# Test-time-training layer: 64-column stationary operands, weight sums held once, the bias product moved

### What is the reference?

```python
def _ln_fused_l2_bwd(x, target, gamma, beta):
    D = x.shape[-1]
    mu = x.mean(-1, keepdims=True)
    std = jnp.sqrt(x.var(-1, keepdims=True) + EPS)
    xh = (x - mu) / std
    gxh = (gamma * xh + beta - target) * gamma
    return (D * gxh - gxh.sum(-1, keepdims=True) - xh * (gxh * xh).sum(-1, keepdims=True)) / (D * std)
...
    def step(carry, x):
        W1_s, b1_s = carry
        xq, xk, xv, eta_mb = x
        Z1 = xk @ W1_s + b1_s
        grad = _ln_fused_l2_bwd(Z1, xv - xk, ln_w, ln_b)
        Attn1 = jnp.tril(xq @ xk.swapaxes(-1, -2))
        b1_bar = b1_s - jnp.tril(eta_mb) @ grad
        Z1_bar = xq @ W1_s - eta_mb * Attn1 @ grad + b1_bar
        last_eta = eta_mb[:, :, -1, :, None]
        W1_new = W1_s - (last_eta * xk).swapaxes(-1, -2) @ grad
        b1_new = b1_s - jnp.sum(last_eta * grad, axis=-2, keepdims=True)
        out = xq + _ln(Z1_bar, ln_w, ln_b)
        return ((W1_new, b1_new), out)
...
    _, ys = jax.lax.scan(step, init, xs)
...
    out = _ln(out, post_norm_weight, post_norm_bias)
    return out @ o_w.T
```

### Which lines change?

- `loss`, `update` and `outputs_of_w` take stationary operands of 64 columns in place of 128, two matmuls for each one before, which write partitions 0 to 63 and 64 to 127. Each half serves one group of 8 heads.
- The weight sums in PSUM hold each group once (`[P, NB * TD]`, 32 columns in place of 64 with zero blocks). `w_now` reads them twice under the mask; `w_wide` is made from the sums in PSUM by one instruction of 256 elements in place of two, and `outputs_of_w` takes `q_wide` as its moving operand.
- Z has two banks. The bias enters Z ahead of the weights' products: `bias_base` adds the bias of one step earlier during the outputs, and `bias_last` adds the last step's part from g and `same_head_w`, between `update` and `loss`. The bias sum (`update_bias`) runs after `loss`, and ScalarE copies it after its root.
- `wq` has three slots, and GpSimd's `q_wide` waits for the outputs that last read its slot.
- The target's gain and the removal of its mean are put into the projection's weights (`w_target`, `beta_target`), made by VectorE ahead of the projections; the per-tile subtraction `less_beta` is gone. The sequence that computes g is left as it was, but for the bank that it reads.

```diff
@@ -1824,24 +1824,28 @@
...
-        w_start = sb("t2_w_start", [P, NB, TG, TD])
+        w_start = sb("t2_w_start", [P, NB, TD])
+        same_head_w = sb("t2_same_head_w", [P, 8, MB])
+        w_target = sb("t2_w_target", [P, DC, D])
+        target_mean = sb("t2_target_mean", [P, DC, TH])
+        beta_target = sb("t2_beta_target", [P, D])
+        beta_mean = sb("t2_beta_mean", [P, TH])
-        less_beta = sb("t2_less_beta", [P, 2, D])
-        wq = sb("t2_wq", [P, 2, NB, WQ])
+        wq = sb("t2_wq", [P, 3, NB, WQ])
-        w_wide = sb("t2_w_wide", [P, 2, NGRP, 8, TD])
+        w_wide = sb("t2_w_wide", [P, 2, NB, 8, TD])
@@ -1937,9 +1942,9 @@
-        Z_BANK, W_BANK, B_BANK, ROW_BANK, OUT_BANK = 0, 1, 2, 4, 6
-        z_and_qk = ps[:, Z_BANK, 0:NB * WQ].rearrange("p (a k) -> p a k", a=NB)
-        z_of = z_and_qk[:, :, 0:TG * TD]
+        Z_BANKS, W_BANK, B_BANK, ROW_BANK, OUT_BANK = (0, 3), 1, 2, 4, 6
+        z_and_qk = [ps[:, k, 0:NB * WQ].rearrange("p (a k) -> p a k", a=NB) for k in Z_BANKS]
+        z_of = [z[:, :, 0:TG * TD] for z in z_and_qk]
@@ -2004,8 +2009,10 @@
                         pool.wait_ge(z_done, m - 1)
                     for b, at in enumerate(tokens(m)):
                         spread(k_wide[:, p, b * DC:(b + 1) * DC], kT[:, :, at], con["row_head"][:, :], 8).then_inc(k_ready, 1)
+                    if m >= 3:
+                        pool.wait_ge(out_done, m - 2)
                     for b, at in enumerate(tokens(m)):
-                        spread(q_wide[:, p, b * DC:(b + 1) * DC, :].rearrange("p a (g t) -> p a g t", g=TG), qT[:, :, at],
+                        spread(q_wide[:, m % 3, b * DC:(b + 1) * DC, :].rearrange("p a (g t) -> p a g t", g=TG), qT[:, :, at],
                                con["row_group"][:, 0::TD], TG).then_inc(q_ready, 1)
 
                     if m % SPAN == 0:
@@ -2025,19 +2032,20 @@
...
-                pe.wait_ge(w_diff, 1)
+                pe.wait_ge(w_diff, 6)
                 for i, t in enumerate(tile_order):
-                        pe.wait_ge(less_ready, i - 1)
+                        pe.wait_ge(c_staged, i - 1)
                     for k, cols in enumerate((slice(0, D), slice(D, 2 * D), slice(2 * D, 2 * D + TH))):
                         for c in range(DC):
-                                           w_tok[:, c, cols], start=c == 0, stop=c == DC - 1)
+                                           w_target[:, c, :] if k == 1 else w_tok[:, c, cols], start=c == 0,
+                                           stop=c == DC - 1)
-                pe.wait_ge(less_ready, NT)
+                pe.wait_ge(c_staged, NT)
                 for i in range(2 * PROJ):
@@ -2050,41 +2058,65 @@
 
                 pe.wait_ge(proj_ready, 2 * PROJ)
                 pe.wait_ge(start_ready, 2)
-                pe.matmul(ps[:, W_BANK, 0:NGRP * TD], ident[:, :], w_start[:, :, :, :].rearrange("p a g e -> p (a g e)"),
-                          start=True, stop=False, skip_group_check=True)
+                pe.matmul(ps[:, W_BANK, 0:NB * TD], ident[:, :], w_start[:, :, :].rearrange("p a e -> p (a e)"),
+                          start=True, stop=False, skip_group_check=True).then_inc(upd_done, 1)
                 pe.matmul(ps[0:8, B_BANK, 0:NGRP * TD], ident[0:8, 0:8], b_start[:, :, :, :].rearrange("p b g e -> p (b g e)"),
-                          start=True, stop=False, skip_group_check=True).then_inc(upd_done, 1)
+                          start=True, stop=False, skip_group_check=True).then_inc(b_upd_done, 1)
                 pe.wait_ge(consts, 4)
 
+                HALF = P // 2
+
+                def bias_base(m):
+
+                    pe.wait_ge(b_ready, max(m, 1))
+                    if m >= 2:
+                        pe.wait_ge(Zc_ready, TG * (m - 1))
+                        pe.wait_ge(mix_ready, TG * (m - 1))
+                    for k in range(2):
+                        at = slice(k * HALF, (k + 1) * HALF)
+                        mm = pe.matmul(z_of[m % 2][at], con["head_tok"][:, at],
+                                       b_now[:, max(m - 1, 0) % 2, :].rearrange("h (a k) -> h a k", a=NB), start=True,
+                                       stop=False, skip_group_check=True)
+                    mm.then_inc(base_done, 1)
+
+                def bias_last(m):
+
+                    for k in range(2):
+                        at = slice(k * HALF, (k + 1) * HALF)
+                        pe.matmul(z_of[m % 2][at], same_head_w[:, k * 4:(k + 1) * 4, :].rearrange("p h t -> p (h t)"),
+                                  g[:, (m - 1) % 2, :, :].rearrange("p (a g) e -> p a (g e)", g=TG), start=False,
+                                  stop=False, skip_group_check=True)
+
                 def loss(m):
 
-                    p = m % 2
                     pe.wait_ge(k_ready, B * (m + 1))
+                    pe.wait_ge(q_ready, B * (m + 1))
                     pe.wait_ge(w_ready, m + 1)
-                    if m >= 1:
-                        pe.wait_ge(Zc_ready, TG * m)
-                        pe.wait_ge(mix_ready, TG * m)
-                    pe.wait_ge(q_ready, B * (m + 1))
                     for a in range(NB):
-                        pe.matmul(ps[:, Z_BANK, a * WQ:(a + 1) * WQ], k_wide[:, p, a].rearrange("p h t -> p (h t)"),
-                                  wq[:, p, a, :], start=a == 0, stop=False, skip_group_check=True)
-                    pe.wait_ge(b_ready, m + 1)
-                    pe.matmul(z_of, con["head_tok"][:, :], b_now[:, p, :].rearrange("h (a k) -> h a k", a=NB), start=False,
-                              stop=True, skip_group_check=True).then_inc(z_done, 1)
+                        for k in range(2):
+                            mm = pe.matmul(ps[k * HALF:(k + 1) * HALF, Z_BANKS[m % 2], a * WQ:(a + 1) * WQ],
+                                           k_wide[:, m % 2, a, k * 4:(k + 1) * 4].rearrange("p h t -> p (h t)"),
+                                           wq[:, m % 3, a, :], start=False, stop=a == NB - 1, skip_group_check=True)
+                    mm.then_inc(z_done, 1)
 
                 def update(m):
 
                     p = m % 2
                     pe.wait_ge(ktok_ready, B * (m + 1))
+                    pe.wait_ge(wwide_ready, m + 1)
                     pe.wait_ge(g_ready, m + 1)
+                    for a in range(NB):
+                        for k in range(TG):
+                            mm = pe.matmul(ps[k * HALF:(k + 1) * HALF, W_BANK, a * TD:(a + 1) * TD],
+                                           k_tok[:, p, a, k * HALF:(k + 1) * HALF], g[:, p, a * TG + k, :], start=False,
+                                           stop=m == STEPS2 - 1, skip_group_check=True)
+                    mm.then_inc(upd_done, 1)
+
+                def update_bias(m):
+
                     pe.wait_ge(b_ready, m + 1)
-                    for a in range(NB):
-                        w2 = TG * TD
-                        pe.matmul(ps[:, W_BANK, a * w2:(a + 1) * w2], k_tok[:, p, a, :],
-                                  g[:, p, a * TG:(a + 1) * TG, :].rearrange("p g e -> p (g e)"), start=False,
-                                  stop=m == STEPS2 - 1, skip_group_check=True)
-                    pe.matmul(ps[0:8, B_BANK, 0:NGRP * TD], head_w[:, :], g[:, p, :, :].rearrange("p g e -> p (g e)"),
-                              start=False, stop=m == STEPS2 - 1, skip_group_check=True).then_inc(upd_done, 1)
+                    pe.matmul(ps[0:8, B_BANK, 0:NGRP * TD], head_w[:, :], g[:, m % 2, :, :].rearrange("p g e -> p (g e)"),
+                              start=False, stop=m == STEPS2 - 3, skip_group_check=True).then_inc(b_upd_done, 1)
 
                 def outputs_of_g(m):
 
@@ -2106,22 +2138,28 @@
                 def outputs_of_w(m):
 
                     p = m % 2
-                    pe.wait_ge(wwide_ready, TG * (m + 1))
-                    for b, tok in enumerate(tokens(m)):
-                        for c in range(DC):
-                            a = b * DC + c
-                            at = a * (MB + 1)
-                            mm = pe.matmul(ps[:, OUT_BANK + p, at:at + MB],
-                                           w_wide[:, p, a * TG:(a + 1) * TG].rearrange("p g h e -> p (g h e)"),
-                                           qT[:, c, tok], start=False, stop=a == NB - 1, skip_group_check=True)
+                    pe.wait_ge(wwide_ready, m + 1)
+                    for a in range(NB):
+                        at = a * (MB + 1)
+                        for k in range(TG):
+                            mm = pe.matmul(ps[k * HALF:(k + 1) * HALF, OUT_BANK + p, at:at + MB],
+                                           w_wide[:, p, a].rearrange("p h e -> p (h e)"),
+                                           q_wide[:, m % 3, a, k * MB:(k + 1) * MB], start=False, stop=a == NB - 1,
+                                           skip_group_check=True)
                     mm.then_inc(out_done, 1)
 
+                bias_base(0)
```

(92 more changed lines are left out.)

### Where does the old version spend its time?

How to read it: one execution, slowest core, us unless ns; L and a number is a source line. 1 busy time by engine, 2 the same in 40 slices (tenths; PEclk the granted TensorE clock), 3 DMA queues, 4 the chain that set the end, 5 groups by cost and what they waited for, 6 DMA issues and landing times. The chain is left out here.

```text
span 2685.0 us, 34509 instructions
## 1 busy us (share of the span) xinstructions
PE 2070.5 (77%) x12323; PEld 1500.9 (56%) x12323; DVE 1419.9 (53%) x3566; ACT 657.0 (24%) x1193; POOL 732.5 (27%) x1009
## 2 busy tenths in 40 slices
PE   5699999879935566389787888888865988975653
PEld 2344445657722565356657777777744654754542
DVE  4477764412246999933336666666677024245222
ACT  3255564212215223221111000000022221214221
POOL 4211110130050666212004333333300000006884
PEclk9799999889977999889895555555567995557897
DMA  3602200623220222100170000000001000045866
GB/s 107 133 2 49 49 2 1 224 102 108 61 76 26 71 71 79 40 0 1 40 120 1 1 1 1 1 1 1 1 0 34 0 10 0 1 118 141 185 107 149
DMA packets 113155, 141.93 MB, mean 53 GB/s; under 512 B 36663, under 2 KB 93532, under 8 KB 112988
## 3 DMA queue, kind: packets, MB, share of 16 engines
q1 hardware_dynamic: 95452, 110.36, 15.0%
q0 software_dynamic: 15360, 27.28, 5.1%
q10 hardware_dynamic: 2176, 2.10, 0.2%
HBM read 96.66 MB, written 43.02 MB: 52 GB/s over the span
## 5 line engine op out<-in xcount | busy, mean ns | idle before, releaser
L708 DVE TENSOR_REDUCE a_negmax<-ps 128x1 f32<-128x512 f32 (+3 forms) x384 | 207.3, 556 | 80.6 <-PE ps L539 37.0
L1359 POOL TENSOR_TENSOR s_drive<-s_size,s_b_wide 128x1024 f32<-128x1024 f32 x64 | 150.7, 2355 | 139.0 <-DVE s_h L1514 71.6
L674 ACT ACTIVATE a_prob<-ps 128x1024 f32<-128x1024 f32 (+1 forms) x192 | 155.2, 810 | 107.8 <-PE ps L569 69.3
L1414 PE MATMUL ps<-ident,s_part 128*128 128x128 f32 x1024 | 129.1, 280 | 65.8 <-DVE s_part L1522 65.8
L1414 PEld LDWEIGHTS ps<-ident,s_part 128*128 128x128 f32 x1024 | 123.0, 193 | 76.2 <-DVE s_part L1522 71.7
L2083 PE MATMUL ps<-t_g,t_k_tok 128*128 128x16 f32 x512 | 119.1, 373 | 58.1 <-issue 58.1
L2017 POOL TENSOR_TENSOR t_k_tok<-t_packed,t_head_w 128x256 f32<-128x256 f32 x128 | 88.5, 712 | 254.4 <-PE ps L2086 254.4
L97 PE MATMUL ps<-ident,xn 128*128 128x128 f32 x256 | 52.5, 372 | 128.8 <-DVE xn L84 127.2
L2083 PEld LDWEIGHTS ps<-t_g,t_k_tok 128*128 128x128 f32 x512 | 114.0, 328 | 63.2 <-issue 63.2
L1514 DVE TENSOR_TENSOR_SCAN s_h<-ps,s_drive 128x1024 f32<-128x1024 f32 x64 | 146.6, 2290 | 2.6 <-POOL s_drive L1359 2.6
L2069 PE MATMUL ps<-t_wq,t_k_wide 128*128 128x48 f32 x512 | 121.7, 412 | 24.6 <-issue 22.9
(11 more groups left out here) (455 smaller groups left out, 4316.9 us busy)
## 6 DMA issues: line engine op xcount, KB each, us to landing
s_b_wide<-s_b_rows SPq DMA_DIRECT2D x32, 512.0 KB, 3.7
m_w_gu<-L_ffn_gate_up SPq DMA_DIRECT2D x64, 192.0 KB, 3.4
a_parts<-a_part SPq DMA_DIRECT2D x48, 128.0 KB, 2.0
a_q_stack<-a_parts SPq DMA_DIRECT2D x96, 64.0 KB, 2.9
a_k_stack<-a_parts SPq DMA_DIRECT2D x96, 64.0 KB, 3.0
m_w_d<-L_ffn_down SPq DMA_DIRECT2D x64, 96.0 KB, 3.8
m_w<-L_ffn_w13T SPq DMA_DIRECT2D x2, 2728.0 KB
m_xe_rows<-m_zeros SPq DMA_DIRECT2D x13, 384.0 KB, 5.7
```

Source lines behind the costliest of these rows:

```text
L674: act.activation(prob[:, s % 2, i % 2 * 2:i % 2 * 2 + 2, q0:CH], ps[:, bank:bank + 2, q0:CH], ACT.Exp).then_inc(exp_ready, 1)
L708: dve.tensor_reduce(negmax[:, g % 2, r, h, i:i + 1], ps[:, PIECE_BANK + every % 2, 0:w], AX.X, ALU.max, negate=True).then_inc(max_ready, 1)
L1359: pool.tensor_tensor(drive[:, s % 2, :], dtx[:, c, span(i)], b_wide[:, i % WIDE, :], ALU.mult).then_inc(drive_ready, 1)
L1414: mm = pe.matmul(y_at(t, s % DC), part[:, s % 2, t * P:(t + 1) * P], ident[:, :], start=False, stop=s % PER_B >= PER_B - DC, skip_group_ch ...
```

### What were the times without the change?

| | before |
|---|---|
| median of three runs | 2679.89 us |
| the profiled execution's own time | 2686.67 us |
| its span in the profile | 2685.0 us |
| TensorE (PE) busy | 2070.5 us (77%) |
| TensorE weight loads (PEld) busy | 1500.9 us (56%) |
| VectorE (DVE) busy | 1419.9 us (53%) |
| ScalarE (ACT) busy | 657.0 us (24%) |
| GpSimd (POOL) busy | 732.5 us (27%) |
| stretch of the 64 steps | about 1419 to 1968 us |

### Faster or slower?

Run time went down by 6.0%.

| | before | after |
|---|---|---|
| median | 2680.51 us (4 runs) | 2518.21 us (4 runs, 2516.97 to 2520.88) |
| ratio, 95% interval | | 0.9395 (0.9378 to 0.9411) |
| span of the profiled execution | 2685.0 us | 2515.2 us |
| g of step 1 to g of step 64 | 1417.3 to 1965.1 us | 1418.5 to 1801.1 us |
| one round of the loop (that stretch / 63) | 8.70 us | 6.07 us |

The kernel became 162.3 us faster. The loop alone is 165.2 us shorter (547.8 against 382.6 us).

What follows compares the result with a forecast made beforehand. It took one serial chain of 8.69 us a round in the 64-step loop as the bound; about 2.1 us saved a step gave minus 134 us, preparation plus 3, hence 2548 us, range 2510 to 2582.

Steps and rivals of the forecast that it cites:

- main mechanism: In the loop's serial chain: 64-column passes in alternating halves, a pair 0.13 us in place of 0.23; bias products leave.
- VectorE's sequence: On the loop's chain, from Square to g: its 3.5 us stays.
- The gain per step: In the loop of 64 steps: net about 2.1 us a step, 64 times, minus 134 us.
- The update: On the loop's chain: sixteen passes in 1.05 to 1.2 us, bias product off the chain, minus 1.0 us a step.
- The loss: On the loop's chain: 1.3 to 1.5 us allowed for its passes, bias product off, minus 1.1 to 1.2 us.
- The new bias product between update and loss: Ahead of the loss: four passes with 64 moving columns, mostly hidden behind VectorE's 0.3 us, plus 0.1 us a step.
- The smaller `w_wide`: VectorE's work in the loop: the saving fell into VectorE's wait and pays nothing.
- The preparation: Ahead of the loop: new preparation of the target weights delays the projections by some 3 us, plus 3 us.
- The clock: In the loop: it was 0.50 and is expected to stay there.
- The rival: Update and loss: non-overlapping 64-column passes cost 0.23 us, groups 3.7 us each, plus 2.6 us a step, 2846 us; slower 0.03.

### Why was the prediction right, and which terms were mis-sized?

The forecast was 2548 us, with a range of 2510 to 2582; the kernel took 2518.2 us instead of 2680.5. Direction, place and main mechanism were right; that VectorE's sequence would get shorter too was not foreseen. The gain per step was put at 2.1 us (its terms add up to 2.0 to 2.1) and was 2.62 (8.69 to 6.07 us in one round of the loop), so the size was short by a fifth. The steps are named below by what lies between them: g, the gradient; `update`, which adds to the weights' sums; `w_now`, VectorE's copy of them; `loss`, which makes Z; Square on ScalarE; and VectorE's sequence to the next g.

**The main cause.** The loop of 64 steps is one serial chain, and the change shortened TensorE's two groups on it. The products of 64 stationary columns in alternating halves, put alone into the kernel before, took it from 2681.8 to 2576.8 us: 105 of the 162 us. In its trace the eight passes of 128 columns, 1.86 and 1.91 us, had become sixteen of 64, 1.04 and 1.10 us. The other 57 us came with the rest of the change: 0.98 us a round by the traces (7.06 to 6.07, which makes 63 us over 64 rounds; no run took its parts one by one), of which 0.61 us in the stretch of the loss and 0.28 us in that of the update, where the bias products had stood, and 0.14 us in VectorE's sequence, against 0.05 us between `w_now` and the loss.

**Why the narrow passes are fast.** The prediction took 0.065 us for a pass from the output products of the kernel before, which already alternated, and laid it to halves that overlap. Both were right. Record by record, passes of 128 stationary columns start 0.213 us apart in the kernel before, and passes of 64 columns start 0.107 us apart within one half of the output. Two narrow passes one behind the other would so cost what a wide one does; what is gained is that two such sequences run side by side. When the sixteen passes of the loss and of the update were issued half by half instead of in turn, six passes still ran at once in the middle of the loss, but only three at its start and end; the loss took 1.52 us instead of 1.10, and the kernel 2569 us instead of 2518. Without any overlap sixteen passes would take about 1.9 us (an estimate: fifteen distances of 0.107 us and a last pass of 0.31 us), which is what the eight wide ones took (1.91 us). So the whole saving of 0.81 us in the loss is overlap; half by half, TensorE found 0.39 us of it by itself, and the alternation is worth the other 0.42. The Trainium skill's page TensorEngine Tiling (Array Packing), section Key Properties, says that different tiles can load weights and multiply in parallel; the trace agrees, with the two sequences side by side.

**The update: minus 1.0 forecast, minus 1.10 measured** (2.31 to 1.21 us from g to `w_now`). Near enough.

**The loss: minus 1.1 to 1.2 forecast, minus 1.42 measured** (2.56 to 1.14 us from `loss` to Square). This is the term that was mis-sized. The prediction allowed 1.3 to 1.5 us for its sixteen passes, because they move 48 columns where the row that it went by moves 17. They took 1.10 us against 1.04: at this size the moving columns hardly count. The kernel before said so already: with 128 stationary columns, 48 moving ones took 1.91 us and 16 took 1.86.

**The new bias product between update and loss: plus 0.1 forecast, nothing found that it costs.** Its four passes take 0.49 us there, but VectorE makes `w_now` meanwhile, and TensorE would wait anyway. The stretch from `w_now` to `loss` did grow by 0.05 us (0.32 to 0.37), but it stays at 0.37 when the bias product is taken out of it, so these 0.05 us have another cause, which stays open. Moved behind the loss's products, it cost 0.23 us a round and 13.5 us in all (2531.7 us).

**VectorE's sequence: no change forecast, minus 0.14 us measured** (3.24 to 3.10), though its instructions are the same. This was missed. In the kernel before, three of them (the products that give Zg, u and the rate, all with both inputs in SBUF) ran beside GpSimd's spreading and took 0.36, 0.33 and 0.28 us; in the kernel after, u and the rate run clear of it, 0.21 and 0.15 us, while another product meets it later, 0.32 instead of 0.22 us. What moved is GpSimd's `q_wide`, which now waits for the outputs (it starts at 1606.28 us, 2.2 us after Square, against 1.2 us in the kernel before); with the narrow passes alone, where it does not wait, the sequence stayed at 3.24 us. With GpSimd's work cut down Zg took 0.22 us too, and the kernel 2505.3 us. So 64 x 0.14, about 9 us of the gain, is laid to a collision that moved: the slowdown beside GpSimd was shown on Zg and `w_wide`, that of u and the rate is read from the traces before and after.

**The smaller `w_wide`: nothing forecast, 3 us measured and not told apart from none.** The old form from SBUF, two instructions in 1.45 us, took the kernel to 2521.5 us, with ratios to before of 0.9401 (0.9385 to 0.9416) and 0.9395 (0.9378 to 0.9411). The reason that was given, that it falls into VectorE's wait for Square, holds for the kernel before, with 1.23 us of wait, but no longer quite in the faster one: the old form delayed the first reduction by 0.2 us on average, of which 0.12 came back as Zg ran clear of GpSimd, and the round grew from 6.07 to 6.15 us.

**The preparation: plus 3 us forecast.** The projections began 4.2 us later (1329.95 to 1334.11 us), 0.9 us of which was there before the layer's VectorE work started. In the time of the first g it can't be found: 1418.5 us in the kernel after, 1414.2 to 1418.4 us in five variants of it with the same preparation, and 1417.3 and 1418.2 us in two kernels with the old one.

**The clock: forecast to stay, and it did**, 0.50 before and after. **The rival** that forecast 2846 us, 64-column passes at 0.23 us because the halves don't overlap, is refuted in both its parts: the halves overlap, and within one half a pass follows the other after 0.107 us.

### What carries over to other kernels?

When small float32 products of block-diagonal operands stand on a serial chain, two products of 64 stationary columns in alternating halves of the output are cheaper than one of 128 columns: 1.10 against 1.91 us for four of them here (eight passes before, sixteen after), and 1.52 us if the halves are not alternated. An additive term is best put where the other engine holds TensorE up anyway, and a VectorE instruction with both inputs in SBUF best where GpSimd rests. Price a group by the row with the same stationary width, and look for two rows that differ only in moving columns before adding for those.

### What did the runs show of the hardware?

- With float32 operands and the clock at 0.50, passes with 128 stationary columns start 0.213 us apart, and passes with 64 columns 0.107 us apart in one half of the output; the two halves run side by side. The distance is the same with 16 and with 48 moving columns at the full width, and with 8 and with 48 at the half width.
- TensorE does not keep the program's order between halves. With `update` and `loss` issued half by half, the first pass of the bias product that stands behind `update` started at 1602.70 us, before the last three of `update` (1602.80 us and later), and so in each of the 63 rounds. In the Trainium skill, TensorE: Matmul & The Clock Gate, section The mechanism, weight loads may be pulled ahead of matmuls in flight, and matmuls keep the program's order in start and end. The loads agree; for the matmuls' starts this trace has it otherwise, and the measurement decides here, as far as records of single passes go.
- VectorE's instructions with both inputs in SBUF take about 1.6 times as long beside GpSimd's spreading: 357 against 222 ns for 64 elements, 680 against 420 ns for 256, while a reduction that reads PSUM takes 214 ns either way, and `w_wide` read from PSUM 0.41 us beside GpSimd's full work. The Trainium skill's page SBUF — State Buffer, section Who interferes with whom, names the case, a VectorE instruction with two SBUF inputs against a GpSimd instruction that reads SBUF; the trace agrees.
